# Attention rows in alternating order, probability rings by size, and weights loaded in 512-byte runs

**Trace summary.** How to read it: one execution, slowest core, us unless ns; L and a number is a source line. 1 busy time by engine, 2 the same in 40 slices (tenths; PEclk the granted TensorE clock), 3 DMA queues, 4 the chain that set the end, 5 groups by cost and what they waited for, 6 DMA issues and landing times.

```text
span 1927.9 us, 35363 instructions; the slowest of 8 cores (1885.3 to 1927.9 us)
## 1 busy us (share of the span) xinstructions
PE 1723.3 (89%) x11696; PEld 1028.0 (53%) x11696; DVE 719.0 (37%) x1655; ACT 557.6 (29%) x1072; POOL 225.5 (12%) x345
## 2 busy tenths in 40 slices
PE   2899988989899999889899999899889999997785
PEld 0234455555556556555556556565556556564454
DVE  0656244424333334323343344324333244323443
ACT  3443023323232233222232233222322233222332
POOL 3000100120001110111110201020101201020001
PEclk9999999999999999999999999999999999999898
DMA  9980647676655566565954766665865776674543
GB/s 150 164 153 4 87 73 110 98 98 80 96 88 91 87 96 96 82 90 86 113 90 66 113 95 95 87 101 86 110 88 73 102 103 96 87 115 66 83 81 57
DMA packets 362333, 180.23 MB, mean 93 GB/s; under 512 B 316464, under 2 KB 334000, under 8 KB 357808
## 3 DMA queue, kind: packets, MB, share of 16 engines
q0 software_dynamic: 49104, 85.55, 33.3%
q1 hardware_dynamic: 308960, 75.63, 26.2%
q10 hardware_dynamic: 4096, 16.79, 3.5%
HBM read 154.35 MB, written 33.55 MB: 97 GB/s over the span
## 4 chain that ended last, share of the span: by engine, by line
PE 69%; DMA 16%; issue 5%; ACT 4%; DVE 3%; SPq 1%; another core or an unknown queue 1%; ACTq 1%; POOL 0%; DVEq 0%; POOLq 0%
PE pj L302 36%; PE pj L314 20%; DMA pp<-pp 14%; PE S L416 5%; PE Ob L428 5%; ACT pp L637 2%; DMA xn<-xb 2%; DVE xn L457 1%; DVE xn L459 1%; SPq L752 1%; ACT gt L647 1%; PE S L353 1%; PE pj L320 1%; DMA wfs<-wf 1%
## 5 line engine op out<-in xcount | busy, mean ns | idle before, releaser
L302 PE MATMUL pj<-xn,wr 128*128 128x512 bf16 x3840 | 906.9, 388 | 15.2 <-DVE xn L459 15.2
L302 PEld LDWEIGHTS pj<-xn,wr 128*128 128x128 bf16 x3840 | 372.6, 100 | 442.9 <-issue 59.9
L637 ACT ACTIVATE pp<-S,negm 128x1024 bf16<-128x1024 f32 (+7 forms) x384 | 330.5, 864 | 538.9 <-DVE negm L517 302.3
L314 PE MATMUL pj<-wfs,xn 128*128 128x256 bf16 x4096 | 473.9, 274 | 6.5 <-DMA wfs<-wf 6.3
L314 PEld LDWEIGHTS pj<-wfs,xn 128*128 128x128 bf16 x4096 | 399.7, 98 | 72.3 <-issue 10.3
L517 DVE TENSOR_REDUCE negm<-S 128x1 f32<-128x1024 f32 (+7 forms) x384 | 350.7, 913 | 210.3 <-PE S L416 170.7
L545 DVE SCALAR_TENSOR_TENSOR gt<-Ob,rcp,gt 128x128 f32<-128x128 f32 x256 | 89.7, 350 | 463.1 <-PE Ob L428 445.4
L428 PE MATMUL Ob<-vt,pp 128*128 128x128 bf16 x2176 | 172.0, 223 | 97.8 <-DMA pp<-pp 88.5
L725 POOL DMA_DIRECT2D out<-gt x128 | 110.8, 865 | 1085.6 <-DVE gt L545 998.3
L428 PEld LDWEIGHTS Ob<-vt,pp 128*128 128x128 bf16 x2176 | 143.5, 99 | 149.2 <-issue 116.8
L416 PE MATMUL S<-kT,qT 128*128 128x512 bf16 (+3 forms) x640 | 169.8, 355 | 42.2 <-ACT pp L637 41.4
(11 more groups left out here) (71 smaller groups left out, 410.8 us busy)
## 6 DMA issues: line engine op xcount, KB each, us to landing
wr<-wkqv POOLq DMA_DIRECT2D x120, 256.0 KB, 5.7
xn<-xb POOLq DMA_DIRECT2D x16, 1024.0 KB, 75.2
out<-xsel ACTq DMA_DIRECT2D x128, 128.0 KB, 2.9
wfs<-wf POOLq DMA_DIRECT2D x64, 256.0 KB, 6.2
out<-gt POOLq DMA_DIRECT2D x128, 128.0 KB, 3.6
pp<-pp SPq DMA_TRANSPOSE x384, 3.6
wfs<-wkqv POOLq DMA_DIRECT2D x2, 1024.0 KB, 70.2
kT<-wkqv POOLq DMA_DIRECT2D x1, 512.0 KB, 75.0
```

The source lines that it names most:

```text
L302: m = nc.tensor.matmul(dst[:, :], w[:, 128 * ch:128 * ch + 128], xn[:, ts, ch, :], start=(ch == 0), stop=(ch == NCH - 1))
L314: m = nc.tensor.matmul(dst, xn[:, tb // 4, ch, 128 * (tb % 4):128 * (tb % 4) + 128], wfs[:, 256 * ch:256 * ch + 256], start=(ch == 0), sto ...
L637: nc.scalar.activation(pt[n % 3][:, 0:k1 - k0], S[:, 1024 * (n % 2):1024 * (n % 2) + k1 - k0], AF.Exp, bias=negm[:, top:top + 1], scale=1. ...
```

**Old kernel.**

| what | value |
|---|---|
| time, median of 3 runs | 1937.01 us (1923.05 to 2165.1) |
| the profiled execution: time / span | 1929.42 us / 1927.9 us |
| PE (TensorE) busy | 1723.3 us, 89% of the span |
| DVE (VectorE) busy | 719.0 us, 37% |
| ACT (ScalarE) busy | 557.6 us, 29% |
| POOL (GpSimd) busy | 225.5 us, 12% |
| the eight cores' spans | 1885.3 to 1927.9 us |
| the eight cores' mean granted clock | 0.966 to 0.981 |
| DMA traffic | 180.23 MB, mean 93 GB/s |

**Task.**

```python
xn = _layernorm(x, axis=-1)                       # x: (4, 2048, 4096)
q, k, v = xn @ Wq.T + bq, xn @ Wk.T + bk, xn @ Wv.T + bv   # 32 query heads, 16 key/value heads of 128
w = softmax(causal(q @ k.T * SCALE))              # per head, 2048 x 2048
s = w @ v
base = xn @ base_W.T                              # 4096 x 4096
inc = top-2 router weights * (xn @ lora_A) @ lora_B
g = _silu(base + inc * SCALING)
return x + s * g
```

**Modification.** Blocks of rows alternate: 15, 0, 15, 0 (the two query heads), then 14, 1, and so on. Probabilities and their transposes each go through a ring of 24 blocks of 128 columns, in which a half takes as many blocks as it has; the sets `older` say which earlier halves each one overwrites. The planned clock in `build_order` now also advances to the modelled end of an exponential when a score or an O needs it, the second half of a long row's scores is placed by that clock, and the lag to O is 8 us (4 us in the last head). Every quarter of a weight group is loaded as four runs of 256 elements for each partition instead of one run of 1024, and the projection takes its chunks in that order. The last Q tiles, the indices and the semaphores follow from these.

```diff
+NPT = 24
+NPTT = 24
+NT = 8
+LAG = 8.0
+LAST_LAG = 4.0
 def step_of(s):
-    return s // 32, 15 - (s % 32) // 2, s % 2
+    r = s % 32
+    pair = r // 4
+    return s // 32, pair if r % 2 else 15 - pair, (r // 2) % 2
...
+def ring_places(blocks):
+
+    place, older, pos, owner = [], [], 0, [None] * blocks
+    for n in range(NHALF):
+        _, k0, k1 = next(h for h in halves_of(step_of_half(n)) if h[0] == n)
+        w = (k1 - k0) // 128
+        if pos + w > blocks:
+            pos = 0
+        place.append(pos)
+        older.append(sorted({o for o in owner[pos:pos + w] if o is not None}))
+        owner[pos:pos + w] = [n] * w
+        pos += w
+    return place, older
...
 def ts_order(i):
-    return (0, 1, 2, 3) if i == 0 else (3, 2, 1, 0)
+    return (0, 1, 2, 3) if i == 0 else (3, 0, 2, 1)
...
+    def put_item(it):
         nonlocal clock
+        if it[0] == "X" and it[2] == 0 and it[1] >= 4:
+            put_needed(("O", it[1] - 4))
+        items.append(it)
+        put.add(it)
+        if it[0] == "O":
+            clock = max(clock, exp_end[halves_of(it[1])[-1][0]] + 3.0) + 0.06 * (step_of(it[1])[1] + 1)
+        elif it[0] == "S":
+            clock = max(clock, exp_end.get(halves_of(it[1])[it[2]][0] - 2, 0.0) + 0.2)
+            clock += (halves_of(it[1])[it[2]][2] - halves_of(it[1])[it[2]][1]) / 2400.0
...
-        weight = [1.0 + 0.6 * step_of(s)[1] / 16.0 for s in range(32 * i, 32 * i + 32)]
+        weight = [1.0 + 0.2 * (step_of(s)[1] >= 8) for s in range(32 * i, 32 * i + 32)]
+        if i == NH - 1:
+            weight = [2.0] * 16 + [1.0] * 16
...
-            for h in range(len(halves_of(s))):
-                items.append(("S", s, h))
-            clock += keys / 2400.0
-            vector_free = max(vector_free, clock) + 0.5 + keys / 960.0 + (0.3 if both else 0.0)
+            if len(halves) == 2:
+                free_for(first + 1)
+                at = max(clock, exp_end.get(first - 1, 0.0) + 0.3)
+                soon.append((at, ("S", s, 1)))
+                at += 0.1 + (halves[1][2] - halves[1][1]) / 2400.0
+            vector_free = max(vector_free + keys / 960.0 + 0.8, at + (halves[-1][2] - halves[-1][1]) / 960.0 + 0.8)
...
-            soon.append((scalar_free + 6.0, ("O", s)))
+            soon.append((scalar_free + (LAG if i < NH - 1 else LAST_LAG), ("O", s)))
...
-                    if n >= 3:
-                        E.wait_ge(*av_ready(n - 3))
+                    for o in PT_OLD[n]:
+                        E.wait_ge(*av_ready(o))
...
             def load_ring(n, group, k):
-                E.dma_start(wr[n % 2][:, 1024 * k:1024 * k + 1024],
-                            wkqv[group, :, 1024 * k:1024 * k + 1024]).then_inc(sem["wr%d_in%d" % (n % 2, k)], 16)
+                pairs = "p (m k c) -> p k m c"
+                E.dma_start(wr[n % 2].rearrange(pairs, m=4, k=4)[:, k],
+                            wkqv[group].rearrange(pairs, m=4, k=4)[:, k]).then_inc(sem["wr%d_in%d" % (n % 2, k)], 16)
...
-                E.dma_start(wfs[:, 1024 * k:1024 * k + 1024],
-                            wf[i, :, 1024 * k:1024 * k + 1024]).then_inc(sem["wf_in%d" % (k // 4)], 16)
+                each4 = "p (h m k c) -> p h k m c"
+                E.dma_start(wfs.rearrange(each4, h=2, m=4, k=4)[:, k // 4, k % 4],
+                            wf[i].rearrange(each4, h=2, m=4, k=4)[:, k // 4, k % 4]).then_inc(sem["wf_in%d" % (k // 4)], 16)
```

More of the change, by code:

```diff
@@ L35, in halves_of @@
     r = s % 32
-    first = 48 * i + (2 * r if r < 16 else 16 + r)
+    first = 48 * i + r + (r + 1) // 2
     nk = 128 * (qb + 1)
@@ L42, in step_of_half, with base_row @@
     r = n % 48
-    return 32 * (n // 48) + (r // 2 if r < 32 else r - 16)
+    return 32 * (n // 48) + (2 * (r // 3) + (1 if r % 3 == 2 else 0))
 def max_no(s):
     return sum(3 if len(halves_of(r)) == 2 else 1 for r in range(s + 1))
+def ring_places(blocks):
[10 more added lines that the diff above has]
+    return place, older
+def base_row(f):
+    return f // 16, (15 - f % 16 // 2) if f % 2 == 0 else f % 16 // 2
 def base_no(i, m):
-    return 16 * i + 15 - m
+    return 16 * i + (2 * (15 - m) if m >= 8 else 2 * m + 1)
 def ts_order(i):
-    return (0, 1, 2, 3) if i == 0 else (3, 2, 1, 0)
+    return (0, 1, 2, 3) if i == 0 else (3, 0, 2, 1)
 def kvq_no(tile):
@@ L81, in build_order @@
         tiles = [("K", p, ts) for ts in ts_order(p)] + [("V", p, ts) for ts in ts_order(p)]
-        tiles += [("Q", p, ts, j) for pair in ((3, 2), (1, 0)) for j in range(2) for ts in pair]
+        tiles += [("Q", p, ts, j) for pair in ((3, 0), (2, 1)) for j in range(2) for ts in pair]
         kvq += [(t, k) for t in tiles for k in range(4)]
     base_at = {}
[L85 to L88, removed]
@@ L90, in build_order @@
-    items, soon, late = [], [], []
-    clock, vector_free, scalar_free, open_av = 0.0, 0.0, 0.0, []
-    def put_ready(upto):
-        nonlocal clock
-        soon.sort()
[L97 to L101, removed]
+    for f in range(NF):
+        p = f % 16 // 2
+        last = f >= NF - 16
+        lead = 1 if last else (3 * p) // 7 + f % 2
+        for k in range(2):
+            at = max(0, 32 * (f // 16) + 4 * p + 2 * (f % 2) - lead + k * last)
+            base_at.setdefault(at, []).append((("F",) + base_row(f), k))
@@ new lines, in build_order @@
+    pt_older, ptt_older = ring_places(NPT)[1], ring_places(NPTT)[1]
+    items, soon, late, put = [], [], [], set()
+    clock, vector_free, scalar_free, exp_end = 0.0, 0.0, 0.0, {}
+    def put_item(it):
+        nonlocal clock
+        if it[0] == "X" and it[2] == 0 and it[1] >= 4:
[7 more added lines that the diff above has]
+            clock += (halves_of(it[1])[it[2]][2] - halves_of(it[1])[it[2]][1]) / 2400.0
@@ L103, in put_piece, with put_ready, put_needed @@
+    def put_ready():
+        soon.sort()
+        while soon and soon[0][0] <= clock:
+            put_item(soon.pop(0)[1])
+    def put_needed(it):
+        soon.sort()
+        while it not in put:
+            put_item(soon.pop([e[1][0] for e in soon].index(it[0]))[1])
     def put_piece(tile, k):
         nonlocal clock
-        put_ready(-1)
-        items.append(("P", tile, k))
+        put_ready()
+        if tile[0] == "F" and k == 0 and base_no(*tile[1:]) >= G:
+            f = base_no(*tile[1:]) - G
+            put_needed(("O", 32 * (f // 16) + 4 * (f % 16 // 2) + 2 + f % 2))
+        put_item(("P", tile, k))
@@ L109, in put_piece, with free_for @@
         while late and late[0][0] <= 0:
-            items.append(late.pop(0)[1])
+            put_item(late.pop(0)[1])
         if tile[0] == "V" and k == 3:
             late.append((1, ("VT", tile[1], tile[2])))
+    def free_for(n):
+        steps = [step_of_half(q) for m in (pt_older[n - 2] if n >= 2 else []) for q in ptt_older[m] + [m - NT]]
+        for t in range(max(steps + [-1]) + 1):
+            put_needed(("O", t))
+        if n >= 2:
+            t = step_of_half(n - 2)
+            put_needed(("X", t, n - 2 - halves_of(t)[0][0]))
     n = 8
@@ L118, in build_order @@
         stop = min(64 * i + 46, len(kvq))
-        weight = [1.0 + 0.6 * step_of(s)[1] / 16.0 for s in range(32 * i, 32 * i + 32)]
-        base = sum(2 * len(base_at.get(s, [])) for s in range(32 * i, 32 * i + 32))
+        weight = [1.0 + 0.2 * (step_of(s)[1] >= 8) for s in range(32 * i, 32 * i + 32)]
+        if i == NH - 1:
+            weight = [2.0] * 16 + [1.0] * 16
+        base = sum(len(base_at.get(s, [])) for s in range(32 * i, 32 * i + 32))
         total, placed = stop - n + base, 0
         for s in range(32 * i, 32 * i + 32):
-            pieces = [(t, k) for t in base_at.get(s, []) for k in range(2)]
+            pieces = list(base_at.get(s, []))
             target = round(total * sum(weight[:s % 32 + 1]) / sum(weight))
@@ L130, in build_order @@
             placed += len(pieces)
-            put_ready(s - 3)
-            keys = 128 * (step_of(s)[1] + 1)
-            both = len(halves_of(s)) == 2
-            for h in range(len(halves_of(s))):
-                items.append(("S", s, h))
-            clock += keys / 2400.0
-            vector_free = max(vector_free, clock) + 0.5 + keys / 960.0 + (0.3 if both else 0.0)
+            put_ready()
+            for e in [e[1] for e in soon if e[1][0] == "S"]:
+                put_needed(e)
+            halves = halves_of(s)
+            first = halves[0][0]
+            free_for(first)
+            put_item(("S", s, 0))
+            at = clock
+            if len(halves) == 2:
[3 more added lines that the diff above has]
+                at += 0.1 + (halves[1][2] - halves[1][1]) / 2400.0
+            keys = 128 * (step_of(s)[1] + 1)
+            vector_free = max(vector_free + keys / 960.0 + 0.8, at + (halves[-1][2] - halves[-1][1]) / 960.0 + 0.8)
             scalar_free = max(scalar_free, vector_free)
-            for h, (_, k0, k1) in enumerate(halves_of(s)):
+            for h, (m, k0, k1) in enumerate(halves):
```

(66 more changed lines are left out.)

**Outcome.** New time over old: 0.9616, so faster.

The changed kernel takes 1862.96 us, the median of five runs, against 1923.05 us for the kernel before in the same session; the ratio is 0.9616, with a 95% interval of 0.9528 to 0.9703.

What follows compares the result with a forecast made beforehand. The prediction took TensorE, waiting on the softmax chain, to bound the kernel from 350 us on: 1937 us less 70 for waits, less 15 for clock, plus 10 for later landings gives 1862 us, range 1812 to 1925.

Steps and rivals of the forecast that it cites:

- What bounds: From 350 us to the end TensorE sets the time; its waits for transposed probabilities and exponentials put 117 us on the path.
- The size of the waits removed: TensorE from 350 us on: 60% of the 117 us of waits for transposes and exponentials goes, 70 us off.
- The clock: TensorE's granted clock: about 3% of 1,550 us busy time, 46 us, is lost; a third comes back, 15 us off.
- The runs: Weight loads in four times as many packets make data land later: 10 us added.
- The rival way to 1980 us: Short weight runs cost nearly as much each as long ones; late landings eat the gain, add some 45 us; slower: 0.10.
- What does it: A short row behind each long one gives exponentials, transposes and scores more filler; no separate size given.
- the sum: Whole kernel: 1937 - 70 - 15 + 10 = 1862 us.

**Why the prediction was right, and where it was right by luck.**

The main cause of the measured gain is the planned distance from the exponential to the second matmul (probabilities with V), 8 us instead of 6. With this number alone put back to 6 us the changed kernel took 1.003 of the time before, against 0.962 with it, and the waits of TensorE for transposed probabilities went from 50.4 to 109.6 us; with this number alone changed, the kernel before fell to 0.973. Second come the short runs of weights: without them the change reached only 0.984.

- **What bounds.** The forecast was that TensorE sets the time and that its waits for transposes and exponentials, 117 us, are what can be won. Right in the main: matmul work was not changed, and idle time fell by 60.4 us and busy time by 22.8 us.
- **The size of the waits removed.** The forecast took 60%, 70 us. Measured: 84.1 to 50.4 us for transposes and 32.9 to 21.5 us for exponentials, together 45.1 us or 39%. This is the term that was mis-sized. The forecast set the distance of 8 us against a median landing of 3.6 us, but the waits come from the late ones: before the change 75.7 of the 84.1 us were waits for transposes that took over 6 us from issue to landing, after it 41.0 of the 50.4 us for transposes that took over 8 us, up to some 12 us.
- **The clock.** Forecast 15 us back. Measured 22.8 us less busy time, of which the mean granted clock, 0.972 before and 0.981 after, accounts for some 16 us. The direction and the mechanism held: with the waits at a distance of 6 us the granted clock from 350 to 1600 us was 0.96, with 8 us 0.99. The 1,550 us of busy time in the forecast were too many; from 350 us on TensorE was busy for 1435 us (1723.3 less 288.1), and 3% of that is 43 us, not 46.
- **The runs.** The forecast charged 10 us for later landings, since weights loaded in runs of 512 bytes come in four times as many packets. Medians did get later, 3.6 to 4.0 us for transposes, and the share of the DMA engines rose as foreseen, yet the sign was wrong: with long runs put back the change took 0.984 instead of 0.962. At the same median (4.2 and 4.0 us) the latest transpose took 22.7 us with long runs and 12.0 us with short ones, and the longest wait of TensorE was 14.3 and 3.5 us. Long runs alone were not enough for this: in the kernel before, which has them, the latest took 12.1 us. There no transpose from 400 to 1600 us met loads of both weight buffers at once; in the changed order 25 to 29 a core did, and among these the latest took 11.0 to 13.0 us with short runs, 17.2 to 22.7 us with long ones. So at least a part of what the short runs do here is to mend a crowding that the new order brought. The rival way to 1980 us assumed that a short run costs nearly as much as a long one. By share and packets of the queue a packet went from 179 to 79 ns (0.291 x 16 x 1578 us / 41,040; 0.331 x 16 x 1495 us / 100,656), so all packets together cost 8% more, and the rival had no ground.
- **What does it.** The forecast named the alternation of rows first, as more filler behind each long row. Wrong: with descending rows, and the spread of pieces that belongs to them, the kernel ran at 0.942 instead of 0.962. In the middle both were alike (1206.0 and 1205.6 us busy from 350 to 1600 us); alternation uses up the projections early, and of the last 70 us TensorE idles 30.8 us instead of 17.4 us, at clocks of 0.85 and 0.81 instead of 1.00. The planned clock that follows the waits and the rings by size gave 0.959 without the first, 0.970 without the second, neither clearly different from the whole. With descending rows this is not the last word on the rings: there the kernel with 8 us and short runs, but three slots and the old plan, took 0.973, and the one with rings and the new plan 0.942, while the wait of ScalarE for a free slot went from 72.4 to 6.7 us.
- **What the sum left out.** It counted from 350 us on. In the first 350 us TensorE did 10.8 us more work after the change (288.10 to 298.89 us; with descending rows 290.57 us), and waits for weights of the feed-forward part, 6.3 us, went to none.

So the sum came out at the measured time by luck in its terms: one was too large, the clock's too small, the first 350 us were not counted, and the runs had the wrong sign. On the runs the Trainium skill has a rule in "DMA: Bandwidth & Descriptors", Queues, rings and completion order: each DMA engine takes turns between its queues a whole packet at a time. The trace agrees in so far as the transposes that landed latest were issued beside long weight runs from two buffers; it does not show the turns themselves, nor that a packet of that page is one of the profile's. The Specifications of the same page of the Trainium skill name 512 bytes as the least size for full rate. Here a packet's cost fell to 0.44 where its bytes fell to 0.41 (57.36 MB / 41,040 and 57.10 MB / 100,656, 1398 and 567 bytes), so little of the rate was lost.

Left open: by what means short runs shorten the late landings; why they give 1.5 points alone and nothing beside the distance of 8 us in the old order, where the latest transposes took 8.5 to 11.7 us on the eight cores with long runs and 9.1 to 11.7 us with short ones; which of the rings, the place of a long row's second half and the 4 us in the last head gives the 3 points with descending rows; and whether the spread of pieces or the row order itself is what costs in the last head. The second half's place and the 4 us were in no run taken back alone.

**What to carry to other kernels.**

Where engines in order follow a planned list, look first at the planned distance between a producer and a consumer that waits for a DMA: 2 us of it were worth 2.7% alone and 4.1% inside the change, more than the short runs (2.3 points) or the rings (0.8) there. Then look at what the longer distance fills: with three slots the wait moved to the engine that writes them. Judge a transfer by the latest landings that the consumer meets, not by the median, and size the bytes of other traffic by that. Keep some independent matmul work for the end of the kernel: an order that balances the middle can leave the last head bare.

**What the runs showed of the hardware.**

- Loads into two weight buffers at once can hold up another queue far beyond its median when they come in long runs: with runs of 2 KB the latest transpose beside such loads took 22.7 us to land and the longest issue on SyncE 11.668 us; with runs of 512 bytes the latest beside such loads took 11.0 us, and no issue over 3.577 us. In the kernel before, with runs of 2 KB and no such overlap, the longest issue was 3.057 us.
- Half-idle stretches of TensorE cost twice: around waits of 6.40 and 5.36 us, in the changed order with long runs, the granted clock was 0.73 over 30 us. In the last stretch of the changed kernel, at granted clocks of 0.85 and 0.81, 16 matmuls of 256 columns took 2.97 us instead of 1.75 us. That is 1.38 and 2.34 columns a ns: the first is toward 1.2 GHz, the second at 2.4 GHz.
